# A three-layer gated graph network on one core: the state update spread over the item border

## The edit

The state update is cut in two. weigh (the difference and its product with z) stays at the end of an item; renew (the last step, which writes hT) moves into the next item, behind the operand sums that read the new aggregate. In that item ScalarE's state_hi goes behind m5's copy and GpSimd's state_lo behind the second t_low. The final add of fin_hi and fin_lo, four instructions on VectorE, becomes one sum on GpSimd into ln_y and two instructions on VectorE; the adds of the pair before sit in items 1 and 2 where they sat in items 0 and 1. The layer norm is centred by ScalarE, with a bias that VectorE prepares, and its low part is taken by GpSimd. t1_sum for the next item moves from the middle of VectorE's list to its end. The preparation of the weights is reordered alike. The core of the diff:

```diff
 # GpSimd
+            def fin_sum(p, m):
+                pool.wait_ge(fin_turned[m], fin_turns(p))
+                pool.tensor_tensor(ln_y[m][:, :, :, :], fin_hi[m][:, :, :, :], fin_lo[m][:, :, :, :],
+                                   ALU.add).then_inc(fin_summed, 1)
             def item(p, q, first, last):
-                l = q // 2
+                l, m = q // 2, q % 2
+                t_low(p, q, 1)
+                if first and q == 0:
+                    rstd(0, 1)
+                t_low(p, q, 2)
                 if not (first and q == 0):
                     state_lo(*before(p, q))
-                for k in range(1, FORMS):
-                    t_low(p, q, k)
+                t_low(p, q, 3)
+                if l == 1 and not last:
+                    rstd(p + 1, m)
...
+                if q < 2 and not first:
+                    fin_sum(p - 1, m)
+                if l == LAYERS - 1 and not last:
+                    ln_lo(p + 1, m)
 # ScalarE
+            def ln_center(p, m):
+                act.wait_ge(ln_nb_ready, graphs(p, m))
+                for c in range(SC):
+                    act.activation(ln_y[m][:, :, c, :], x_in[m][:, c, :].rearrange("p (d i) -> p d i", i=P), ACT.Relu,
+                                   bias=ln_nb[m][:, c:c + 1], scale=ln_rs[m][:, c:c + 1]).then_inc(ln_centered, 1)
...
                 if not (first and q == 0):
-                    state_hi(*before(p, q), first)
+                    act.wait_ge(z1_sig, halves(*before(p, q), DC - 1))
...
                 act.activation(m5_sb, p_ps[:, :, :], ACT.Copy).then_inc(m5_copied, 1)
+                if not (first and q == 0):
+                    state_hi(*before(p, q), first)
                 t_high(p, q, 3)
                 if l == LAYERS - 1 and not last:
-                    act.wait_ge(ln_centered, graphs(p + 1, m))
-                    ln_hi(m)
+                    ln_hi(p + 1, m)
+                if q in (3, 4) and not last:
+                    ln_center(p + 1, q - 3)
...
                 r_gate(a_ps, 0, r1_sig)
-                elif q < ITEMS - 1 or not last:
-                    t1_high(*following(p, q))
...
+                if (q < ITEMS - 1 or not last) and not (first and q == 0):
+                    t1_high(*following(p, q))
                 act.wait_ge(z1_ready, items(p, q))
                 z_gate(b_ps, 0, z1_sig)
 # VectorE
             def add_out(p, m):
                 dve.wait_ge(xo_loaded[m], loads(p))
-                dve.wait_ge(fin_turned[m], fin_turns(p))
-                for fin, done in ((fin_hi[m], out_hi_added), (fin_lo[m], out_added)):
...
+                dve.wait_ge(fin_summed, graphs(p, m))
+                for d in range(DC):
+                    part = x_out[m][:, :, d * P:(d + 1) * P]
+                    dve.scalar_tensor_tensor(out=part, in0=ln_y[m][:, d, :, :], scalar=1.0 / H_SCALE, in1=part,
+                                             op0=ALU.mult, op1=ALU.add).then_inc(out_added, 1)
...
                 for j in range(DC):
                     low_agg(p, q, j)
+                if not start:
+                    renew(*before(p, q))
                 t4_sum(p, q)
-                if q < 2 and not first:
-                    add_out(p - 1, m)
+                if q in (1, 2) and not first:
+                    add_out(p - 1, q - 1)
...
-                    dve.wait_ge(ln_hi_ready, graphs(p + 1, m))
-                    ln_lo(m)
...
-                elif q < ITEMS - 1 or not last:
-                    dve.wait_ge(t1_lo_ready, items(p, q))
-                    t1_sum(*following(p, q))
...
                 if ahead:
-                    dve.wait_ge(ln_rstd_ready, graphs(p + 1, m))
-                    ln_scale(m)
-                    dve.wait_ge(ln_rs_ready, graphs(p + 1, m))
-                    ln_center(m)
-                update(p, q)
+                    ln_offset(p + 1, m)
+                if (q < ITEMS - 1 or not last) and not start:
+                    dve.wait_ge(t1_lo_ready, items(p, q))
+                    t1_sum(*following(p, q))
+                if q == ITEMS - 1 and last:
+                    add_out(p, 0)
+                weigh(p, q)
```

More of the change, by code:

```diff
@@ L126, in gnn_kernel @@
         ln_rs = [sb(f"ln_rs{m}", [P, SC], F32) for m in range(2)]
+        ln_nb = [sb(f"ln_nb{m}", [P, SC], F32) for m in range(2)]
         ln_y = [sb(f"ln_y{m}", [P, DC, SC, P], F32) for m in range(2)]
@@ L204, in gnn_kernel @@
         out_turned = sem("out_turned")
-        out_hi_added = sem("out_hi_added")
+        fin_summed = sem("fin_summed")
+        ln_nb_ready = sem("ln_nb_ready")
         out_added = sem("out_added")
@@ L305, in load_x @@
                 if p > 0:
-                    sp.wait_ge(ln_centered, graphs(p - 1, m))
+                    sp.wait_ge(ln_centered, SC * graphs(p - 1, m))
                 sp.dma_start(x_in[m][:, :, :], graph(x, p, m)).then_inc(x_loaded[m], 16)
@@ L444, in form_low, with ln_lo @@
                                    ALU.subtract).then_inc(form_lo_ready, 1)
-            def item(p, q, first, last):
-                l = q // 2
+            def ln_lo(p, m):
+                pool.wait_ge(ln_hi_ready, graphs(p, m))
+                pool.tensor_tensor(nat_lo[m][:, :, :, :], ln_y[m][:, :, :, :], nat_hi[m][:, :, :, :],
+                                   ALU.subtract).then_inc(ln_lo_ready, 1)
+            def fin_sum(p, m):
+                pool.wait_ge(fin_turned[m], fin_turns(p))
+                pool.tensor_tensor(ln_y[m][:, :, :, :], fin_hi[m][:, :, :, :], fin_lo[m][:, :, :, :],
+                                   ALU.add).then_inc(fin_summed, 1)
+            def item(p, q, first, last):
+                l, m = q // 2, q % 2
[3 more added lines that the diff above has]
+                t_low(p, q, 2)
                 if not (first and q == 0):
                     state_lo(*before(p, q))
-                for k in range(1, FORMS):
-                    t_low(p, q, k)
+                t_low(p, q, 3)
+                if l == 1 and not last:
+                    rstd(p + 1, m)
                 if first and q == 0:
-                    rstd(0, 1)
+                    ln_lo(0, 1)
                 if first and q % 2 == 1 and l + 1 < LAYERS:
@@ L456, in item @@
                         form_low(l + 1, k)
-                if l == 1 and not last:
-                    rstd(p + 1, q % 2)
+                if q < 2 and not first:
+                    fin_sum(p - 1, m)
+                if l == LAYERS - 1 and not last:
+                    ln_lo(p + 1, m)
                 if q == 0:
@@ L464, in item @@
                     t1_low(*following(p, q))
+                else:
+                    fin_sum(p, 0)
             def pair(p, first=False, last=False):
@@ L470, in _ @@
             rstd(0, 0)
+            ln_lo(0, 0)
             form_low(0, 0)
@@ L486, in _, with ln_hi @@
         def _(act):
-            def ln_hi(m):
-                act.activation(nat_hi[m][:, :, :, :].rearrange("p d c i -> p (d c i)"), ln_y[m][:, :, :, :].rearrange("p d c i -> p (d c i)"), ACT.Relu).then_inc(ln_hi_ready, 1)
+            def ln_center(p, m):
[3 more added lines that the diff above has]
+                                   bias=ln_nb[m][:, c:c + 1], scale=ln_rs[m][:, c:c + 1]).then_inc(ln_centered, 1)
+            def ln_hi(p, m):
+                act.wait_ge(ln_centered, SC * graphs(p, m))
+                act.activation(nat_hi[m][:, :, :, :], ln_y[m][:, :, :, :], ACT.Copy).then_inc(ln_hi_ready, 1)
             def state_hi(p, q, first):
@@ L535, in item @@
                 act.activation(m5_sb, p_ps[:, :, :], ACT.Copy).then_inc(m5_copied, 1)
+                if not (first and q == 0):
+                    state_hi(*before(p, q), first)
                 t_high(p, q, 3)
                 if l == LAYERS - 1 and not last:
-                    act.wait_ge(ln_centered, graphs(p + 1, m))
-                    ln_hi(m)
-                if first and q % 2 == 0 and l + 1 < LAYERS:
-                    split_layer(l + 1)
+                    ln_hi(p + 1, m)
+                if q in (3, 4) and not last:
+                    ln_center(p + 1, q - 3)
+                if first and q in (1, 2):
+                    split_layer(q)
+                if first and q % 2 == 1 and l + 1 < LAYERS:
+                    split_forms(l + 1)
                 act.wait_ge(r1_ready, items(p, q))
@@ L544, in item @@
                 if first and q == 0:
-                    act.wait_ge(ln_centered, 2)
-                    ln_hi(1)
-                elif q < ITEMS - 1 or not last:
-                    t1_high(*following(p, q))
+                    ln_center(0, 1)
+                    ln_hi(0, 1)
                 act.wait_ge(r2_ready, items(p, q))
@@ L557, in item @@
                                    scale=gate_unscale[:, 0:1]).then_inc(n_tanh, 1)
-                if first and q % 2 == 1 and l + 1 < LAYERS:
-                    split_forms(l + 1)
+                if (q < ITEMS - 1 or not last) and not (first and q == 0):
```

(48 more changed lines are left out.)

## The computation

```python
h = jnp.maximum(_layernorm(x, axis=-1), 0.0)
A = (adj != 0).astype(x.dtype)
for i in range(3):
    m = jnp.einsum('bnd,de->bne', h, weight[i])
    aggr = jnp.einsum('bst,bsd->btd', A, m)
    h = _gru_cell(aggr, h, w_ih, w_hh, b_ih, b_hh)
return x + h

def _gru_cell(inp, h, w_ih, w_hh, b_ih, b_hh):
    i_r, i_z, i_n = jnp.split(inp @ w_ih.T + b_ih, 3, axis=-1)
    h_r, h_z, h_n = jnp.split(h @ w_hh.T + b_hh, 3, axis=-1)
    r = jax.nn.sigmoid(i_r + h_r)
    z = jax.nn.sigmoid(i_z + h_z)
    n = jnp.tanh(i_n + r * h_n)
    return (1.0 - z) * n + z * h
```

## Where the time went without the edit

| what | value |
|---|---|
| time, median of 3 runs | 1945.61 us (1934.11 to 1946.62) |
| the profiled execution | 1936.19 us, its span 1933.3 us |
| PE busy | 1772.4 us, 92% |
| DVE busy | 1486.0 us, 77% |
| ACT busy | 1085.4 us, 56% |
| POOL busy | 869.5 us, 45% |
| mean granted TensorE clock | 0.992 of full speed |

### Profiler output for the unedited kernel

One profiled execution on the slowest core, in us unless ns is written; L12 is line 12 of the kernel. 1 busy time (PEld: TensorE's weight loads), 2 busy tenths in 40 slices (PEclk: granted clock), 3 DMA queues, 4 the chain that ended last, 5 costly groups with the idle time before them and its releaser, 6 DMA issues.

```text
span 1933.3 us, 32226 instructions
## 1 busy us (share of the span) xinstructions
PE 1772.4 (92%) x12007; PEld 1166.6 (60%) x12007; DVE 1486.0 (77%) x2109; ACT 1085.4 (56%) x1884; POOL 869.5 (45%) x563
## 2 busy tenths in 40 slices
PE   8889998989999899998999989898998999989997
PEld 5555665656566566665656666565665656656565
DVE  7677778777778787878777778777777878787766
ACT  5445555655555565555555656555555555655554
POOL 3544445353544445344444453535354444444532
PEclk9899999999999999999999999999999999999999
DMA  4323323232333324233233232323233332332221
GB/s 136 98 55 99 77 55 109 65 98 65 71 92 76 98 66 107 49 73 96 76 98 76 54 108 66 97 64 90 73 76 98 76 98 57 73 93 54 55 61 44
DMA packets 337758, 153.27 MB, mean 79 GB/s; under 512 B 270656, under 2 KB 321088, under 8 KB 337728
## 3 DMA queue, kind: packets, MB, share of 16 engines
q1 hardware_dynamic: 337728, 152.88, 31.6%
HBM read 69.47 MB, written 16.78 MB: 45 GB/s over the span
## 4 chain that ended last, share of the span: by engine, by line
issue 39%; PE 23%; POOL 19%; DVE 12%; ACT 6%; DMA 0%; POOLq 0%; DVEq 0%; SPq 0%; ACTq 0%
POOL t_lo L437 8%; POOL hT L419 4%; POOL hT_lo L425 3%; DVE x_out L658 3%; POOL t_lo L431 3%; PE b_ps L938 2%; ACT r_sb L511 2%; PE b_ps L942 2%; PE b_ps L940 2%; ACT t_hi L501 2%; ACT n_sb L555 2%; PE a_ps L942 2%; PE agg_ps L965 2%; PE agg_ps L963 2%; PE a_ps L938 1%
## 5 line engine op out<-in xcount | busy, mean ns | idle before, releaser
L425 POOL TENSOR_TENSOR hT_lo<-hT,hT_hi 128x1024 f16<-128x1024 f32 x95 | 204.7, 2155 | 845.9 <-ACT hT_hi L496 845.9
L437 POOL TENSOR_TENSOR t_lo<-t_sb,t_hi 128x512 f16<-128x512 f32 x288 | 423.6, 1496 | 0.0
L963 PE MATMUL agg_ps<-mask,nat_hi 128*128 128x512 f16 x768 | 292.2, 381 | 10.9 <-DVE n_sb L709 8.4
L511 ACT ACTIVATE r_sb<-a_ps,bsum,gate_unscale 128x256 f32<-128x256 f32 x192 | 98.0, 560 | 354.5 <-PE a_ps L942 354.5
L965 PE MATMUL agg_ps<-mask,nat_lo 128*128 128x512 f16 x768 | 292.1, 380 | 0.0
L555 ACT ACTIVATE n_sb<-n_sb,bih_sb,gate_unscale 128x512 f32<-128x512 f32 x192 | 145.8, 806 | 91.5 <-DVE n_sb L709 91.5
L496 ACT ACTIVATE hT_hi<-hT 128x1024 f16<-128x1024 f32 x95 | 100.4, 1057 | 171.8 <-DVE hT L724 171.8
L774 DVE TENSOR_TENSOR stage<-b_ps,stage 128x512 f32<-128x512 f32 x96 | 66.3, 691 | 151.5 <-PE b_ps L942 151.5
L506 ACT ACTIVATE t_hi<-t_sb 128x512 f16<-128x512 f32 x288 | 168.9, 617 | 5.2 <-DVE t_sb L684 1.9
L938 PE MATMUL b_ps<-t_hi,form_hi 128*128 128x256 f16 x384 | 106.0, 276 | 67.2 <-POOL t_lo L437 66.7
L715 DVE SCALAR_TENSOR_TENSOR r_sb<-n_sb,hT 128x1024 f32<-128x1024 f32 x96 | 118.4, 1233 | 63.3 <-ACT n_sb L555 63.3
(11 more groups left out here) (149 smaller groups left out, 5160.9 us busy)
## 6 DMA issues: line engine op xcount, KB each, us to landing
adj_in<-adj SPq DMA_DIRECT2D x32, 1024.0 KB, 8.0
x_in<-x SPq DMA_DIRECT2D x32, 512.0 KB, 4.0
x_out<-x SPq DMA_DIRECT2D x32, 512.0 KB, 4.0
out<-x_out SPq DMA_DIRECT2D x32, 512.0 KB, 2.9
nat_hi<-hT_hi SPq DMA_TRANSPOSE x64, 3.1
nat_lo<-hT_lo SPq DMA_TRANSPOSE x64, 3.1
stage<-w_t SPq DMA_DIRECT2D x3, 256.0 KB, 4.6
stage<-wih_t SPq DMA_DIRECT2D x2, 384.0 KB, 4.1
```

Of the source, the lines that this page charges most:

```text
L425: pool.tensor_tensor(hT_lo[m][(l + 1) % 2][:, :, :], hT[m][:, :, :], hT_hi[m][(l + 1) % 2][:, :, :], ALU.subtract).then_inc(h_lo_ready, 1)
L437: pool.tensor_tensor(t_lo[:, k, :, :], t_sb[:, k, :, :], t_hi[:, k, :, :], ALU.subtract).then_inc(t_lo_ready, 1)
L511: act.activation(r_sb[:, j, t * HN:(t + 1) * HN], src[:, j, :], ACT.Sigmoid, bias=bsum[:, j:j + 1], scale=gate_unscale[:, 0:1]).then_inc(d ...
L963: pe.matmul(agg_ps[:, j, :], nat_hi[m][:, j, c, :], mask[m][:, c, :], start=c == 0, stop=False)
```

## A guess before measuring

The prediction took TensorE, busy for 92% of the span, to bound the kernel, with only its waiting to be won. Its terms, 66.7 + 23 - 8 = 82 us off, gave 1864 us, range 1825 to 1905.

## Measured

Change in run time: -3.4%.

The changed kernel takes 1873.21 us (median of 4, 1865.55 to 1882.45) where the kernel before takes 1939.86 us beside it: a ratio of 0.9658, with a 95% interval of 0.9594 to 0.9721. The profiled execution took 1882.45 us, the slowest of the four, with a span of 1880.5 us.

The account below looks back on a forecast made before the run.

Parts of the forecast that it names:

- the first wait: TensorE's b_ps products waiting for GpSimd's t_lo, 66.7 us in 74 places: the whole 66.7 us was to go.
- little to win elsewhere: Items without adds: they take 17.98 us before the change, so little was to be won there.
- about half of 46.9 us stays: TensorE's p_ps wait for VectorE's sum: about half was to stay in the two items with an add; 23 us off.
- the other half of this wait: Rest of the 46.9 us p_ps wait: taking the layer norm's low part off VectorE was to clear it.
- the 8 us of new short waits: Loss of about 8 us from GpSimd's added sum and low part, ScalarE's centring and the state's later transposes.
- two main terms: The gains in the sum: 66.7 us off b_ps's wait for t_lo, 23 us off p_ps's wait for VectorE.
- The rival that was named: TensorE waits for state turned late behind a store, 2 us in 64 items: about 1992 us; slower by over 1%: 0.05.

## Looking back

### Why the time fell, and why the prediction held for a partly wrong reason

The forecast was 1864 us, 82 us off the time before. Measured were 1873.21 us, a ratio of 0.9658, 67 us off the 1939.86 us beside it. An item is one layer of one graph, six make a pair.

**The main cause.** TensorE no longer waits for GpSimd's low parts of the operand sums: 66.7 us in 74 places before, none after. ScalarE and GpSimd now split the operands ahead of the state, and four of the six items run at TensorE's own pace of 17.80 us where they took 18 to 21 us. That this is the work of the new order is shown by putting the old order of the state update back alone: the wait returns with 81.5 us in 93 places. But that kernel still took only 1896.53 us, 2.1% less than before, for with the old order and two adds the wait for VectorE's sum into p_ps was 1.5 us; so the new order is worth 23 us beside the rest of the change, and it needs that rest. With the new order alone, on the old kernel, the time was 2074.38 us, 7.0% slower than before; with everything but the halved final adds it was 1961.09 us, 1.3% slower. Together they win 3.4%.

**Right: the first wait.** The prediction took the whole 66.7 us off, and all of it went.

**Right: little to win elsewhere.** It said so of the items without adds, which took 17.98 us at best; they take 17.80 us now. Items 4 and 5, which held the low part of the layer norm on VectorE, went from 19.4 to 17.80 us, and neither half of the change did that alone: with the new order alone they took 20 to 22 us, with the rest alone 19.69 us. No TensorE product of the steady part waits directly for the work that GpSimd took over.

**The step that failed: "about half of 46.9 us stays".** This was the wait for VectorE's sum into p_ps, of which 23 us were taken off. It grew to 72.7 us. That the new order brings it back is shown by the kernel with the old order and the halved adds, where it was 1.5 us. Three things were mis-sized.

- The two adds were taken as half of 5.55 us, and they take 3.57 us. Cutting GpSimd's concurrent operation from 2.38 to 0.69 us, with VectorE's work unchanged, brought them to 1.88 us and the wait to 24.4 us. So two thirds of the wait, 48.3 us, come from GpSimd's stretching of VectorE's adds.
- The last step of the state update, 1.22 us at the end of an item, was moved in front of the adds and there takes 1.86 us. In the prediction it had no place ahead of the p_ps sum at all, and it takes back nearly all of the 5.55 - 3.57 = 1.98 us that the halving gives.
- The adds moved from items 0 and 1 to items 1 and 2, and item 2 holds the statistics of the layer norm, 1.39 us more ahead of the same sum. Item 1 takes 19.42 us and item 2 mostly 22.3 to 23.5 us. In the last pair, which has no statistics, item 2 takes 19.41 us.

The prediction also had the low part of the layer norm clear the other half of this wait. There was no other half: the trace before has 44.5 of the 46.9 us in the two items with an add of the later pairs.

By the prediction's own sum, 66.7 + 23 - 8 = 82; with this wait as measured, and without the 8 us of new short waits, of which the steady part shows none, it is 66.7 - 25.8 = 41 us, which would have forecast 1905 us, the edge of the range. The profiled span fell by 52.8 us, and all of that is waiting, for TensorE was busy for 1772.4 us in both kernels: its listed waits fell from 156 to 104 us. So some 11 us came from small waits that the sum had not counted, such as the 8.4 us in which agg_ps waited for VectorE. The profiled execution was the slowest of the four. The total was near partly by luck, since one of its two main terms had the wrong sign.

**Not foreseen: the clock.** Before the change TensorE's granted clock was full over the whole steady part. After the change it falls to its lower level in 12 of the 15 later pairs, right at the end of the wait in item 2. The first products behind the 3.04 us wait, and products after the clock is back, in the changed kernel:

```profile
1008.79 0.40 PE L956 MATMUL p_ps<-agg_hi,form_hi 128*128 128x256 f16 x1 [3.04 <-DVE p_ps L788]
1008.98 0.42 PE L958 MATMUL p_ps<-agg_lo,form_hi 128*128 128x256 f16 x1
...
1012.39 0.27 PE L956 MATMUL b_ps<-t_hi,s_hi 128*128 128x256 f16 x1
1012.50 0.27 PE L958 MATMUL b_ps<-t_lo,s_hi 128*128 128x256 f16 x1
```

Busy time of PE (with the number of products), granted clock, DMA share and GB/s of the same stretch:

```profile
1008.80:1012.10 3.30, 3.30 (x16) 0.50 0.99 201
```

The same product starts every 0.21 us at 1.2 GHz and every 0.11 us at 2.4 GHz. Some 15 of them ran at the lower level, about 1.5 us on top of the 3.04 us. Together they nearly explain an item 2 of 22.64 us: 17.80 + 3.04 + 1.5 = 22.3. In the two items 2 that had the same wait of 3.03 us and no fall of the clock the time was 21.01 us; measured from there, the twelve falls cost some 24 us over the span. That is a large part of why PE's busy time did not go down though the products are the same and stand closer together: with the adds behind the p_ps sum and the transposes ahead of the stores, where the clock is full in the steady part, it was 1738.3 us. The Trainium skill, "TensorE: Matmul & The Clock Gate", section "What's actually happening", says that the clock is gated by how busy the engine has been; the trace agrees in that the clock fell, in the steady part, only behind the longer waits, in 12 of 14 cases of about 3.04 us, and never after the 1.4 us waits of item 1.

**The rival that was named.** The slower ending was to be a store that waits for the moved add and holds the state's transposes behind it. In the changed kernel TensorE waits for none of them. But the mechanism is real and close by: with the adds moved behind the p_ps sum the p_ps wait vanished, a wait of 78.6 us for the turned state took its place, and the time stayed at 1870.06 us. With the transposes put ahead of the store in the queue as well, the time was 1773.21 us and every steady item took 17.80 us. So what the change left on the table in the steady part was the adds' place in VectorE's list and the store's place in the queue, some 100 us in all.

**Open.** In the profiled execution of the changed kernel PE stood still without a releaser at the start of two pairs, whose item 0 took 26.72 and 27.02 us instead of 17.80 us, 18 us in all. The kernel with the new order alone had four such pairs, the others none. The pages of these two kernels list 36 and 54 packets in the instruction queue and all the others 18, so nine more for each standstill; the numbers match, but no run tested whether the one makes the other. The cause wasn't tried, and how often it comes in the other three executions (1865.55 to 1876.63 us) is not known. Also not tried one by one are the layer norm's move off VectorE, t1_sum's move to the end of its list, and the adds' move by one item: every kernel here has them all or none.

### What to carry to other kernels

Where one engine bounds most stages, an operation that moves delays whatever stands behind it in its engine's list, up to the next result that the bounding engine waits for: count the list between two hand-overs, at the durations that it has beside the other engines' work, and not the sum over the stage. The parts of a change need not add up (here +7.0% and -2.1% alone, together -3.4%), since removing one wait only pays when the next engine is not already late. When work is moved later, follow it into the DMA queue too: a store that waits for it holds every transfer issued behind it.

### What the runs showed of the hardware

**VectorE and GpSimd slow each other where both operands of VectorE's instruction lie in SBUF.** VectorE's state step took 1.22 us beside an idle GpSimd and 1.86 us beside its subtractions. GpSimd's subtraction of 128x512 took 1.16 us with VectorE idle and 1.60 us and more beside such steps. The rows of the kernel before, VectorE's step and then GpSimd, which was idle until 897.01 and again, with VectorE idle too, before 906.33:

```profile
894.54 1.22 DVE L724 SCALAR_TENSOR_TENSOR hT<-n_sb,r_sb 128x1024 f32<-128x1024 f32 x1
```

```profile
897.01 2.14 POOL L425 TENSOR_TENSOR hT_lo<-hT,hT_hi 128x1024 f16<-128x1024 f32 x1 [8.56 <-ACT hT_hi L496]
...
906.33 1.16 POOL L431 TENSOR_TENSOR t_lo<-t_sb,t_hi 128x512 f16<-128x512 f32 x1 [2.49 <-ACT t_hi L501]
```

The two adds took 1.88 or 3.57 us, as GpSimd's operation beside them took 0.69 or 2.38 us. The operand sum from agg_ps, with one operand in PSUM, took 0.68 us in every case. The Trainium skill, "SBUF — State Buffer", section "Who interferes with whom", says that an instruction of VectorE with two SBUF inputs contends with a GpSimd instruction that reads SBUF. Its section "Summary: rules for kernel authors" says that the second one to issue blocks until the first is through. The trace agrees: the 1.69 us by which both shrank together fit that, and so does the second add, which started at 1003.9 us, took 2608 ns and ended some 0.6 us after GpSimd's subtraction of 1003.59 to 1005.97 us.

**A wait of 3 us costs more than 3 us.** Waits of 1.4 us in item 1 left the clock full. After 12 of the 14 waits of about 3.04 us in item 2 of the later pairs the products started at half pace, which made the item 1.3 to 2.5 us longer than the 21.01 us of the two items where they did not. With four adds, where the waits reach 5.2 us, the mean granted clock was 0.957, and with the new order alone, where they reach 5.8 us, 0.949.
